# Writing out two engines' loops over tiles in a fused attention, SwiGLU and quantised-FFN kernel

**Profile.** The page is one execution under the profiler, slowest core; times in us unless marked ns, Lnnn a source line. Parts: engine busy times, 40 slices in busy tenths (PEclk is TensorE's granted clock), DMA queues, the critical chain, the costliest instruction groups (busy, mean ns, idle before and its releaser), DMA issues.

```text
span 2933.3 us, 44908 instructions
## 1 busy us (share of the span) xinstructions
PE 2834.0 (97%) x14776; PEld 2216.6 (76%) x14826; DVE 1676.7 (57%) x2486; ACT 1378.6 (47%) x2592; POOL 561.1 (19%) x666
## 2 busy tenths in 40 slices
PE   7999999999999999999999999999999999999997
PEld 5777777777776888887888788888777777777774
DVE  4855756757568444535453435444666566566566
ACT  4865856758668343434343343334333333333331
POOL 2211211211112030303021211203113113113100
PEclk9999999999999999999999999999999999999999
DMA  5323323324234300101010101031101011011001
GB/s 169 81 73 100 86 75 82 88 73 97 72 93 144 122 15 36 38 13 50 0 50 0 50 0 50 15 129 61 43 33 43 1 43 43 0 43 43 0 29 44
DMA packets 51770, 163.22 MB, mean 56 GB/s; under 512 B 8608, under 2 KB 8608, under 8 KB 41888
## 3 DMA queue, kind: packets, MB, share of 16 engines
q1 hardware_dynamic: 51616, 161.26, 17.9%
HBM read 85.73 MB, written 25.17 MB: 38 GB/s over the span
## 4 chain that ended last, share of the span: by engine, by line
PE 77%; issue 13%; DVE 5%; POOL 3%; ACT 1%; DMA 0%; DVEq 0%; POOLq 0%; ACTq 0%; SPq 0%
PE bank L715 33%; PE bank L741 12%; PE bank L427 7%; PE bank L349 5%; PE bank L404 5%; PE bank L458 4%; PE bank L364 3%; PE bank L508 3%; PE bank L875 2%; DVE xr L844 1%; POOL ss L244 1%; PE bank L287 1%; DVE ytmp L841 1%; PE bank L250 1%; POOL sq L236 1%
## 5 line engine op out<-in xcount | busy, mean ns | idle before, releaser
L715 PE MATMUL bank<-h,up 128*128 128x512 f32 x6144 | 1474.1, 396 | 28.8 <-DVE hid L968 14.8
L715 PEld LDWEIGHTS bank<-h,up 128*128 128x128 f32 x6144 | 1153.4, 188 | 297.2 <-DVE hid L968 18.8
L420 ACT ACTIVATE P<-bank,negmax 128x512 f32<-128x512 f32 x512 | 352.5, 690 | 159.7 <-DVE negmax L409 155.3
L409 DVE TENSOR_REDUCE negmax<-bank 128x1 f32<-128x512 f32 x512 | 350.5, 686 | 124.4 <-PE bank L404 120.8
L732 ACT ACTIVATE act<-bank 128x512 f32<-128x512 f32 x256 | 152.5, 596 | 479.9 <-PE bank L715 462.2
L741 PE MATMUL bank<-hidden,dn 128*128 128x512 f32 x1536 | 367.7, 389 | 0.0
L771 DVE TENSOR_TENSOR prod<-bank,act 128x512 f32<-128x512 f32 x128 | 88.5, 691 | 457.3 <-PE bank L715 457.3
L427 PE MATMUL bank<-ident,P 128*128 128x128 f32 x2048 | 317.0, 278 | 22.0 <-ACT PT L439 19.9
L741 PEld LDWEIGHTS bank<-hidden,dn 128*128 128x128 f32 x1536 | 288.3, 188 | 59.9
L427 PEld LDWEIGHTS bank<-ident,P 128*128 128x128 f32 x2048 | 260.2, 143 | 79.7 <-ACT PT L439 20.9
L274 POOL TENSOR_TENSOR nrm<-nrm 128x4 f32<-128x4 f32 x72 | 29.9, 415 | 1471.4 <-DVE nrm L264 1467.6
(11 more groups left out here) (108 smaller groups left out, 2862.3 us busy)
## 6 DMA issues: line engine op xcount, KB each, us to landing
QK<-stage SPq DMA_DIRECT2D x384, 128.0 KB, 2.3
xn<-x SPq DMA_DIRECT2D x24, 1024.0 KB, 4.8
xr<-x SPq DMA_DIRECT2D x24, 1024.0 KB, 4.8
x<-xr SPq DMA_DIRECT2D x16, 1024.0 KB, 4.1
rawB<-wB SPq DMA_DIRECT2D x16, 768.0 KB, 6.1
rawC<-wC SPq DMA_DIRECT2D x16, 512.0 KB, 3.3
out<-xr SPq DMA_DIRECT2D x7, 1024.0 KB, 3.9
rawD<-wD SPq DMA_DIRECT2D x8, 512.0 KB, 5.9
```

The costliest lines, as they stand in the source:

```text
L409: dve.reduce_max(negmax[:, n:n + 1], bank[S_BANK[n % 3]][:, :], AX.X, negate=True).then_inc(s_nm, 1)
L420: act_.activation(P[:, n % 4], bank[S_BANK[n % 3]][:, :], ACT.Exp, bias=negmax[:, n:n + 1], accum_out=sums[:, n // UN % 2, c:c + 1]).then_ ...
L715: mm = pe.matmul(bank[to][:, :], up[:, p, a, D * half + 128 * kt:D * half + 128 * kt + 128], h[:, par, c, kt], start=(k == 0), stop=(k == 11))
```

**Starting point.**

| what | value |
|---|---|
| three runs | 2931.84, 2935.82, 2938.13 us |
| profiled execution | 2935.13 us, its span 2933.3 us |
| TensorE (PE) busy | 2834.0 us, 97% of the span |
| VectorE (DVE) busy | 1676.7 us, 57% |
| ScalarE (ACT) busy | 1378.6 us, 47% |
| instruction queues of the DMA | 1.41 and 0.56 MB |
| instructions executed | 44908 |

**Task.**

```python
def _L0(x, t, ...):
    x = x + a_alpha * _attention(_ada_rmsnorm(x, t, ...), W_q, W_k, W_v, W_o)   # softmax(scale q k) v
    return x + f_alpha * _swiglu(_ada_rmsnorm(x, t, ...), gate_w, hidden_w, out_w, out_b)

def _L1(x, cond, norm_w, up_w, down_w):
    h = x * (scale[:, None, :] * jax.lax.rsqrt(ms + EPS))
    val, gate = jnp.split(h @ up_w.T, 2, axis=-1)
    h = val * jax.nn.gelu(gate, approximate=False)
    hq = act_quant(h)             # 127 / max|row|
    return hq @ weight_quant(down_w).T + x
```

**Modification.** ScalarE's and VectorE's outer loops over tiles of A and C, and their inner loops over j in C, become Python loops, so that every tile has its own instructions with constant semaphore values. The operations, their order on each engine, the tiles and the semaphores stay. The loops of TensorE, GpSimd and SyncE, and all loops in stage B, stay as they are.

```diff
         def act_C(act_, t, par, prev=True, cur=True, norm=True):
...
-            if cur:
-                with act_.Fori(0, 2) as i:
-                    for r in range(4):
-                        step(4 * i + (2 + r), r % 2, jp=hid[:, 4 * i + r])
-            for j in range(10, JT):
+            for j in range(2, JT):
                 step(j, j % 2, end=(j == JT - 1))
...
         def dve_C(...):
...
-            step(2, 2, jp=2)
-            with dve.Fori(0, 2) as i:
-                for r in range(4):
-                    step(4 * i + (3 + r), 3 + r)
-            for j in range(11, JT):
+            for j in range(2, JT):
                 if norm and j == 11:
                     norm_start(dve, T + 1, N_BANK)
-                step(j, j, jp=j, ahead=(j < JT - 1), end=(j == JT - 1))
+                step(j, j, ahead=(j < JT - 1), end=(j == JT - 1))
...
-            with act_.Fori(0, B - 1) as b:
+            for b in range(B - 1):
                 act_A(act_, b, False)
             act_A(act_, B - 1, True)
...
             act_C(act_, 0, 0, prev=False)
-            with act_.Fori(0, B // 2 - 1) as i:
-                for par in (1, 0):
-                    act_C(act_, 2 * i + (2 - par), par)
-            act_C(act_, B - 1, 1, norm=False)
+            for t in range(1, B):
+                act_C(act_, t, t % 2, norm=(t < B - 1))
...
-            with dve.Fori(0, B - 1) as b:
+            for b in range(B - 1):
                 dve_A(dve, b, False)
...
             dve_C(dve, 0, 0, prev=False)
-            with dve.Fori(0, B // 2 - 1) as i:
-                for par in (1, 0):
-                    dve_C(dve, 2 * i + (2 - par), par)
-            dve_C(dve, B - 1, 1, norm=False)
+            for t in range(1, B):
+                dve_C(dve, t, t % 2, norm=(t < B - 1))
```

More of the change, by code:

```diff
@@ L929, in act_C, with step @@
             T, s = 2 * B + t, JT * (B + t)
-            def step(j, p, j0=False, end=False, jp=None):
+            def step(j, p, j0=False, end=False):
                 if not cur:
@@ L940, in step @@
                 act_.wait_ge(s_mul, s + j + 1)
-                act_.activation(act[:, p], block(j, par) if jp is None else jp, ACT.Abs).then_inc(s_abs, 1)
+                act_.activation(act[:, p], block(j, par), ACT.Abs).then_inc(s_abs, 1)
             step(0, 0, j0=True)
@@ L1074, in dve_C, with step @@
                 maximum(1, 1)
-            def step(j, r, jp=None, ahead=True, end=False):
+            def step(j, r, ahead=True, end=False):
                 if end:
@@ L1079, in step @@
                         split_up_lo(dve, s + j + 1, 0, 1 - r % 2, rawC)
-                elif r != 2 or not isinstance(j, int):
+                elif j > 2:
                     split_up_lo(dve, s + j + 1, j + 1, 1 - r % 2, rawC)
-                product(j, r % 2, jp)
+                product(j, r % 2, j)
                 if prev and ahead:
```

**After the run.** The kernel now needs 1.3% less time.

The kernel takes 2895.81 us (median of four runs, 2895.06 to 2898.66) against 2934.91 us before, a ratio of 0.9868 with a 95% interval of 0.9856 to 0.988. The profiled execution after is the slowest of its four; its span is 2896.9 us against 2933.3 us, 36.4 us less.

A forecast was written before the change was run, and what follows sets the result against it. TensorE, busy for 97% of the span, was taken to bound all three stages. From 2935.8 us, 35 us for the attention and 6 us for stage C came off, giving about 2895 us, within 2882 to 2916 us.

The forecast's parts named there:

- The attention, forecast at 35 us: Stage A: six returns of ScalarE's tile loop, each costing 5.9 us, would go, 35 us in all.
- The split into 3.2 us of idle and up to 3.4 us of slow clock per return: Stage A: each return idles TensorE up to 3.2 us and loses 3.4 us to slow clock, 6.6 us at most.
- the first tile, which enters without a return: Stage A: this tile reached the same work 5.9 us sooner than the next, so 5.9 us was taken for each return.
- The reason for the stop: Stage A: ScalarE's gap of about 4.05 us at each return was read as the jump back and its instruction fetch.
- Stage C, forecast at 6 us: Stage C: two returns, a little for falls of the clock and perhaps the loop's end would give 5 to 7 us.
- The price of VectorE's two returns: Stage C: 108.5 us from tile to tile within a pass, 110.5 us over a return, so 1.9 us each.
- The end of the loop: Stage C: the outer loop's end was named as perhaps adding to the gain of 5 to 7 us, without its own size.
- Stage B, forecast as unchanged: Stage B: all of it was to stay as it was, with no gain or loss.
- The way to a slower kernel: Stage A: instructions used once still fetched, ScalarE and VectorE both stalling every tile, about 2971 us; chance of slower 0.04.

**Why the prediction was right, and what it missed.**

The main cause: six times, where ScalarE's loop over attention tiles returned, ScalarE stood still for 4.05 us just ahead of a copy that TensorE needed next, TensorE idled up to 3.2 us, and its granted clock then fell: from 178 to 182 us, with TensorE busy throughout, it was 0.50, the lower of its two levels (1.2 GHz). With ScalarE's attention loop alone written out the kernel took 2900.5 us, and the tile period fell from 116.0 to 110.2 us, as in the full change. The rest of the gain is stage C's: with that stage alone written out the kernel took 7.1 us less.

TensorE's windows before, behind the first return:

```profile
178.00:180.00 2.00, 2.00 (x9) 1.87 (x10) 0.92 (x5) 0.80 (x3) 0.20 (x1) 0.50 0.47 197
180.00:182.00 2.00, 2.00 (x10) 1.72 (x9) 1.63 (x3) 1.00 (x3) 1.44 (x8) 0.50 0.00 0
```

**The attention, forecast at 35 us: right.** Six periods are 35.4 us shorter, and the last tile 1.1 us. The split into 3.2 us of idle and up to 3.4 us of slow clock per return fits: TensorE's waits for that copy fell by 18.8 us, 3.1 us a return, and from 176 to 184 us its clock was 0.57 before and is 1.00 after. Taking the first tile, which enters without a return, as the model for all was what gave 5.9 us and not 6.6.

**The reason for the stop: right in kind, half of the story.** The prediction called it the jump and its fetch of instructions. That it is the return, and its place, is shown: with all loops kept and only the return moved to where ScalarE idled 6.3 us anyway, the kernel took 2899.9 us. But the prediction took 4.05 us as the price of a return. With the loops kept and only the 1 MB store of the tile issued a little later, the stop was 1.83 us, the tile period 112.7 us and the kernel 2911.3 us. In the trace before, the packet of instructions comes only when that store is nearly done, and ScalarE goes on about 1.6 us later; with the store out of the way the packet comes at once, again some 1.6 us ahead of the copy. So the store lengthened the stop by over 2 us. Of the shorter stop about 0.7 us is there without any return, as a wait for TensorE's transposes; the return itself added some 3.4 us beside the store and 1.1 us without it. The trace doesn't name the engine that a packet is for, but the runs show that this one was ScalarE's: with only ScalarE's return moved it comes at 159.6 to 159.8 us, in ScalarE's long idle; with only ScalarE's loop written out there is none between 149.8 and 208.5 us, though VectorE still returns.

The Trainium skill (Runtime: NRT & Kernel Launch, section Instruction fetch mechanics) says that a taken branch whose target isn't in the engine's small instruction memory forces a fetch by DMA before execution goes on. The stops agree with it: each of them, 4.05 us behind a store and 1.83 us without, has a packet of instructions about 1.6 us ahead of ScalarE's next copy.

**Stage C, forecast at 6 us: right in sum, in part by luck.** It is 6.0 us shorter, and 7.1 us came of writing out this stage alone. In four traces with its loops kept it took 877.2 to 881.5 us, in two with them written out 872.4 and 872.9 us. The price of VectorE's two returns was read rightly, 1.9 us each. In the trace before VectorE stood for 2.49 us between the last sum of a tile and the first product of the next; TensorE idled for 1.46 us behind it, and its next 24 matmuls took 5.91 us in place of 5.49 us:

```profile
2362.57 0.69 DVE L968 TENSOR_TENSOR hid<-bank,act 128x512 f32<-128x512 f32 x1 [2.49 <-issue]
```

```profile
2363.32 5.91 PE L715 MATMUL bank<-h,up 128*128 128x512 f32 x24 [1.46 <-DVE hid L968]
2379.19 3.01 PE L715 MATMUL bank<-h,up 128*128 128x512 f32 x12 [1.85 <-DVE hid L968]
```

After the change VectorE's two operations lie end to end at the same boundary, and TensorE has no wait there:

```profile
2327.22 0.69 DVE L1017 TENSOR_TENSOR xr<-xr,ytmp 128x512 f32<-128x512 f32 x1
2327.84 0.68 DVE L964 TENSOR_TENSOR hid<-bank,act 128x512 f32<-128x512 f32 x1
```

Yet the tile period over this return fell only from 110.5 to 110.0 us. TensorE has another idle of 1.85 us in every tile, which stays; the clock falls behind it in some tiles and not in others. In this tile the same twelve matmuls took 3.01 us before (the row at 2379.19 us) and 4.61 us after:

```profile
2345.08 4.61 PE L715 MATMUL bank<-h,up 128*128 128x512 f32 x12 [1.85 <-DVE hid L964]
```

Each trace has two tiles with such a fall, so over the whole stage the falls nearly cancel.

The end of the loop, which the prediction named for the remainder, gave nothing: the marks ahead of it and behind it lie 46.7 us apart in both traces (2767.12 to 2813.82 us before, 2730.70 to 2777.39 us after), and VectorE's last sum and next product lie end to end there before the change too. About 1.6 us came in the first tile of the stage instead (from its start to a group of L715 early in the second tile, at 2139.26 and 2107.25 us: 84.9 us before, 83.3 us after). That this is the loops' is not shown: from the start of the stage to the next mark, at 2217.45 us before, it is 163.1 us before and 161.4 us after, but also 161.4 us with all loops kept and only ScalarE's return in the attention moved, and 165.0 us with ScalarE's attention loop alone written out. Two returns make 3.8 of the forecast 6 us; that something else made up the rest is luck.

**Stage B, forecast as unchanged: missed by 5.2 us.** Its code is the same, and TensorE's waits in it are too: 10.5 us in six waits for the product L771, before and after. But the clock falls behind such an idle in one case and not in another. TensorE's timeline at the same boundary, before and then after; the idle is 1.75 and 1.77 us, and the same twelve matmuls take 3.01 and 4.61 us:

```profile
1240.07 3.01 PE L715 MATMUL bank<-h,up 128*128 128x512 f32 x12 [1.75 <-DVE prod L771]
```

```profile
1204.48 4.61 PE L715 MATMUL bank<-h,up 128*128 128x512 f32 x12 [1.77 <-DVE prod L771]
```

The clock, over windows of 9 us at four of these boundaries after:

```profile
1203.00:1212.00 9.00, 7.52 (x26) 6.04 (x27) 6.05 (x10) 3.21 (x5) 0.00 (x0) 0.81 0.60 233
1338.00:1347.00 9.00, 7.17 (x25) 5.43 (x24) 6.39 (x10) 2.64 (x5) 0.00 (x0) 0.81 0.47 176
...
1608.00:1617.00 9.00, 7.16 (x25) 5.45 (x24) 6.39 (x9) 1.87 (x4) 0.43 (x1) 0.81 0.42 146
1744.00:1753.00 9.00, 7.14 (x25) 5.45 (x24) 6.38 (x9) 1.78 (x5) 0.60 (x1) 0.81 0.39 147
```

Four boundaries of stage B show 0.81 after, one (at 1642 us) before. Three falls more at 1.6 us, the difference of the two rows of L715, are 4.8 of the 5.2 us. The profiled execution, at 2898.66 us, is the slowest of the four with the change; the other three are 2.4 to 3.6 us shorter, and how many falls they had isn't known. The kernel with ScalarE's attention loop alone written out starts stage B at nearly the same time as after (mark at 919.10 against 918.55 us) and takes 1100.3 us for it, as before; the kernel with all loops kept and only ScalarE's return moved starts it at 919.29 us, has three falls and takes 1104.2 us. So the falls come and go with the loops written out or not, and nothing shows them to be a property of the change; what decides on them stays open. The Trainium skill (TensorE: Matmul & The Clock Gate, section What's actually happening) says that the windows in which TensorE's activity is judged run on freely and don't start anew with the kernel; like idles with and without a fall agree with that.

**The way to a slower kernel: didn't come.** Code that runs once, stalling both engines once a tile, would have given 2971 us. After the change neither ScalarE's exponentials nor its copies in the attention show a wait for "issue", and the packets of the second instruction queue fell from 68 to 54. In stage C, from its second tile on, ScalarE's waits for "issue" ahead of L732 rose from 6 (9.5 us) to 74 (117.7 us), but those put down to TensorE at the same line fell from 74 (108.2 us) to 1 (2.3 us), and TensorE waits for ScalarE nowhere in that stage. That straight code is fetched too, but not at a moment when an engine needs it, is argued from this and not shown.

**What to carry to other kernels.**

A loop's return was an idle of 1.8 to 4.1 us on its engine here, and it costs what the engine behind it then lacks, clock included; so look first for the place where that engine idles anyway, and put the return there: that gave here as much as writing out the loop. Look also at which large transfer is issued just before a return. In this kernel, with TensorE 97% busy, an idle of 3.1 us cost 5.9 us, nearly twice its length, for the clock that fell behind it.

**What the runs showed of the hardware.**

A 1 MB store lengthened an engine's stop at a return from 1.83 to 4.05 us, though the packet of instructions itself is small. ScalarE's attention loop showed a stop at its six returns and none at its end, where the engine goes on to the code behind it: the gap there, ahead of the last tile's first copy, is 0.69 us, as without a loop, against 4.05 us at a return. And idles of 1.7 to 1.9 us on TensorE were followed by a fall of the clock at one boundary of stage B before and at four after, in code that didn't change: these two kernels differ by 5 us there.
